# Refill order, split turns, low parts and small loads around the first experts of a two-layer gated block

**Profile.** The page is one execution under the profiler, slowest core; times in us unless marked ns, Lnnn a source line. Parts: engine busy times, 40 slices in busy tenths (PEclk is TensorE's granted clock), DMA queues, the critical chain, the costliest instruction groups (busy, mean ns, idle before and its releaser), DMA issues. The chain is left out here.

```text
span 290.8 us, 6687 instructions; the slowest of 8 cores (286.5 to 290.8 us)
## 1 busy us (share of the span) xinstructions
PE 269.4 (93%) x2723; PEld 221.7 (76%) x2723; DVE 186.8 (64%) x363; ACT 187.8 (65%) x326; POOL 169.0 (58%) x177
## 2 busy tenths in 40 slices
PE   5897999998898799999999999999999789999993
PEld 1675888886687688888888865867777567888882
DVE  3767635999569947465663736688788843764343
ACT  2579767981877568585868567778516846973550
POOL 3009797699789997969599534839445000560000
PEclk9999999999999799999999999999999957999999
DMA  6899597669996486748767570440300000000001
GB/s 163 216 334 210 185 281 231 202 117 281 288 296 241 149 291 169 265 148 219 219 189 246 158 276 2 147 147 22 127 2 0 6 0 0 2 3 0 2 0 37
DMA packets 24971, 42.66 MB, mean 147 GB/s; under 512 B 1842, under 2 KB 17260, under 8 KB 24940
## 3 DMA queue, kind: packets, MB, share of 16 engines
q1 hardware_dynamic: 24784, 42.10, 48.5%
q10 hardware_dynamic: 156, 0.13, 0.1%
HBM read 41.97 MB, written 0.26 MB: 145 GB/s over the span
## 5 line engine op out<-in xcount | busy, mean ns | idle before, releaser
L210 POOL TENSOR_TENSOR g_ws_split<-g_ws_raw,g_ws_split 128x512 bf16<-128x512 f32 x104 | 131.4, 1298 | 77.9 <-ACT g_ws_split L205 62.0
L945 PE MATMUL banks<-g_sh_zt,g_ws_split 128*128 128x256 bf16 x960 | 114.5, 275 | 7.3 <-DVE g_e_hg L1004 5.2
L945 PEld LDWEIGHTS banks<-g_sh_zt,g_ws_split 128*128 128x128 bf16 x960 | 93.8, 99 | 21.0 <-DVE g_e_hg L1004 5.9
L205 ACT ACTIVATE g_ws_split<-g_ws_raw 128x1024 bf16<-128x1024 f32 x72 | 71.9, 1053 | 13.7 <-DMA g_ws_raw<-in_L_ffn_W 11.0
L962 PE MATMUL banks<-g_ws_split,g_e_hg 128*128 128x256 bf16 x576 | 71.0, 275 | 0.1
L962 PEld LDWEIGHTS banks<-g_ws_split,g_e_hg 128*128 128x128 bf16 x576 | 56.8, 99 | 7.7 <-DVE g_kv_kt L587 0.4
L1004 DVE TENSOR_TENSOR g_e_hg<-banks,g_e_hg 128x512 bf16<-128x512 f32 x48 | 33.0, 688 | 41.6 <-ACT g_e_hg L988 41.5
L998 DVE SCALAR_TENSOR_TENSOR banks<-banks,g_eb_col,g_e_acted 128x256 f32<-128x256 f32 x64 | 28.1, 485 | 23.9 <-PE banks L945 23.9
L982 ACT ACTIVATE g_e_acted<-banks,g_eb_col 128x256 f32<-128x256 f32 x64 | 26.8, 472 | 15.9 <-PE banks L945 15.9
L988 ACT ACTIVATE g_e_hg<-banks 128x512 bf16<-128x512 f32 x48 | 28.5, 595 | 12.8 <-DVE banks L998 12.3
L210 DVE TENSOR_TENSOR g_ws_split<-g_ws_raw,g_ws_split 128x2048 bf16<-128x2048 f32 (+1 forms) x11 | 25.4, 2306 | 0.5 <-ACT g_ws_split L205 0.5
(11 more groups left out here) (264 smaller groups left out, 301.0 us busy)
## 6 DMA issues: line engine op xcount, KB each, us to landing
g_ws_raw<-in_L_ffn_W SPq DMA_DIRECT2D x23, 1024.0 KB, 9.3
g_ws_raw<-in_L_ffn_w SPq DMA_DIRECT2D x16, 512.0 KB, 4.5
g_ws_raw<-in_L_xattn_Wkv SPq DMA_DIRECT2D x3, 1024.0 KB, 8.2
g_ws_split<-in_L_xattn_Wkv SPq DMA_DIRECT2D x1, 1024.0 KB, 20.3
g_ws_split<-in_L_ffn_W SPq DMA_DIRECT2D x1, 1024.0 KB, 17.9
g_ws_raw<-in_L_xattn_Wq SPq DMA_DIRECT2D x1, 1024.0 KB, 6.2
g_ws_raw<-in_L_xattn_Wout SPq DMA_DIRECT2D x1, 1024.0 KB, 5.3
dp_ctx<-in_ctx SPq DMA_DIRECT2D x1, 512.0 KB, 4.8
```

Of the source, the lines that this page charges most:

```text
L205: act.activation(self.split[:, i % self.SPLIT, 0, cols], self.source(i)[:, cols], ACT.Copy).then_inc(self.s_high, 1)
L210: low = eng.tensor_tensor(self.split[:, i % self.SPLIT, 1, cols], self.source(i)[:, cols], self.split[:, i % self.SPLIT, 0, cols], ALU.sub ...
L945: mm = pe.matmul(self.S.ps[:, bank, i * T:(i + 1) * T], self.in_weights(which, wp)[:, k, m * P:m * P + P], self.S.zt[:, ap, k, :], start=( ...
```

**Old kernel.**

| | us |
|---|---|
| median of 3 runs | 293.0 (292.75 to 296.61) |
| profiled execution | 292.48 |
| its span, slowest core | 290.8 (the eight: 286.5 to 290.8) |
| TensorE busy | 269.4 (93%) |
| ScalarE, VectorE, GpSimd busy | 187.8, 186.8, 169.0 |
| granted TensorE clock, the eight cores | 0.973 to 0.982 |

**Task.**

```python
def _L0_ffn_ref(x, Wg, bg, W0, b0, W1, b1, W2, b2):       # x: 16 x 128 x 256, hidden 1024, top 2 of 8
    gate_logits = x @ Wg + bg
    top_vals, top_idx = jax.lax.top_k(gate_logits, TOP_K)
    w = jax.nn.softmax(top_vals, axis=-1)
    combine = jnp.sum(jax.nn.one_hot(top_idx, NUM_EXPERTS, dtype=x.dtype) * w[..., None], axis=-2)
    h = jnp.einsum('td,edh->eth', xf, W0) + b0[:, None, :]
    g = jax.nn.silu(jnp.einsum('td,edh->eth', xf, W1) + b1[:, None, :])
    y = jnp.einsum('eth,ehd->etd', h * g, W2) + b2[:, None, :]
    out = jnp.einsum('te,etd->td', combine.reshape(n * s, NUM_EXPERTS), y)

x = x + tanh(g_xattn[0]) * L0_xattn(layernorm(x))
x = x + tanh(g_ffn[0]) * L0_ffn(layernorm(x))
x = x + tanh(g_xattn[1]) * L1_xattn(layernorm(x), ctx)    # kv = context @ Wkv
x = x + tanh(g_ffn[1]) * L1_ffn(layernorm(x))             # latent attention and 8 experts
```

**Modification.** The refill order of the raw places becomes 1, 2, 0, 3. Chunk 4's low part goes from GpSimd to VectorE, in turn 1. The turn in which ScalarE splits a chunk comes from a table, and VectorE takes its low parts one turn later. GpSimd waits, ahead of its next low part, for VectorE's low part of the chunk before. The small loads of the last attention, second attention and second router are issued behind chunks 9 and 10. Constants of GpSimd and VectorE and the gate's small steps move to other turns. Turn 0 runs its high weight passes on both matrices first and its low passes last.

```diff
--- before.py
+++ after.py
@@ -137,6 +137,7 @@
     PIECES = 4
     HALVES = KC // 2
     KEYS, FFN0, VALUES = (0, 4), 1, HALVES + 3 * E
+    REFILL = (1, 2, 0, 3)
     POOL_FIRST = {FFN0: 1, FFN0 + 1: 2, KEYS[0]: 3}
     Q, OUT, FFN1 = VALUES + HALVES, VALUES + HALVES + 1, VALUES + HALVES + 2
     N = FFN1 + E
@@ -170,11 +171,11 @@
 
     def on_vector(self, i):
 
-        return i == self.OUT or any(i == self.expert(e)[2] for e in range(E))
+        return i in (self.KEYS[1], self.OUT) or any(i == self.expert(e)[2] for e in range(E))
 
     def place(self, i):
 
-        return i if i < len(self.places) else (i - len(self.places)) % self.RAW
+        return i if i < len(self.places) else self.REFILL[(i - len(self.places)) % self.RAW]
 
     def source(self, i):
         return self.places[self.place(i)]
@@ -182,7 +183,7 @@
     def load(self, sp, i):
         if i >= len(self.places):
 
-            before = i - (len(self.places) if i < len(self.places) + self.RAW else self.RAW)
+            before = self.place(i) if i < len(self.places) + self.RAW else i - self.RAW
             sp.wait_ge(self.s_high, 2 * (before + 1))
             self.ready(sp, before)
         at = 0
@@ -921,6 +922,25 @@
         return self.S.ps[:, self.UB[n % 2] if self.gated else n % 4, :]
 
 
+    def first_up(self, pe):
+        gate, up, down = self.chunks(0)
+        for wp in (0, 1):
+            for which, bank, done in (gate, self.GB[0], self.s_gate), (up, self.UB[0], self.s_up):
+                if wp == 0:
+                    pe.wait_ge(self.stream.s_high, 2 * (which + 1))
+                else:
+                    self.stream.ready(pe, which)
+                passes = [ap for w, ap in PASSES if w == wp]
+                for i in range(2):
+                    for ap in passes:
+                        for k in range(KD):
+                            last = wp == 1 and ap == passes[-1] and k == KD - 1
+                            mm = pe.matmul(self.S.ps[:, bank, i * T:(i + 1) * T], self.in_weights(which, wp)[:, k, i * P:i * P + P],
+                                           self.S.zt[:, ap, k, :], start=(wp == 0 and i == 0 and ap == passes[0] and k == 0),
+                                           stop=last, skip_group_check=True)
+                if wp == 1:
+                    mm.then_inc(done, 1)
+
     def up(self, pe, n):
         e, mp = divmod(n, self.pairs)
         gate, up, down = self.chunks(e)
@@ -1418,18 +1438,20 @@
         self.wraw = c.sb("wraw", [P, KD, D + 2 * LAT])
         self.braw = c.sb("braw", [1, 2 * D + 2 * LAT])
 
-    def load(self, sp):
+    def load(self, sp, part):
         A, rows = self.A, lambda m: m.rearrange("(k p) c -> p k c", p=P)
-        sp.dma_start(self.wraw[:, :, 0:D], rows(A["L1_ffn_q_w"])).then_inc(self.s_w, 16)
-        sp.dma_start(self.wraw[:, :, D:D + LAT], rows(A["L1_ffn_k_w"])).then_inc(self.s_w, 16)
-        sp.dma_start(self.wraw[:, :, D + LAT:], rows(A["L1_ffn_v_w"])).then_inc(self.s_w, 16)
-        at = 0
-        for name in ("L1_ffn_q_b", "L1_ffn_o_b", "L1_ffn_k_b", "L1_ffn_v_b"):
-            n = A[name].shape[0]
-            sp.dma_start(self.braw[0:1, at:at + n], A[name].rearrange("(a n) -> a n", a=1)).then_inc(self.s_b, 16)
-            at += n
-        sp.dma_start(self.ow[:, :], A["L1_ffn_o_w"][0:LAT, :]).then_inc(self.s_o, 16)
-
+        if part == 0:
+            sp.dma_start(self.wraw[:, :, 0:D], rows(A["L1_ffn_q_w"])).then_inc(self.s_w, 16)
+        if part == 1:
+            sp.dma_start(self.wraw[:, :, D:D + LAT], rows(A["L1_ffn_k_w"])).then_inc(self.s_w, 16)
+            sp.dma_start(self.wraw[:, :, D + LAT:], rows(A["L1_ffn_v_w"])).then_inc(self.s_w, 16)
+        if part == 2:
+            at = 0
+            for name in ("L1_ffn_q_b", "L1_ffn_o_b", "L1_ffn_k_b", "L1_ffn_v_b"):
+                n = A[name].shape[0]
+                sp.dma_start(self.braw[0:1, at:at + n], A[name].rearrange("(a n) -> a n", a=1)).then_inc(self.s_b, 16)
+                at += n
+            sp.dma_start(self.ow[:, :], A["L1_ffn_o_w"][0:LAT, :]).then_inc(self.s_o, 16)
 
     def consts(self, pool):
 
@@ -1703,6 +1725,9 @@
         N0, N1, LAG = ffn0.n, ffn1.n, Experts.LAG
         PER = ffn0.pairs
         AHEAD = Stream.KEYS[1] + 3
+
+        TURN = (0, 1, 2, 2, 3, 4, 5, 6, 8, 9, 10, 12, 13, 14, 16, 17, 18, 20, 21, 22, 23, 24, 25, 26, 27, 28, 29, 30)
+        split_at = lambda i: TURN[i - Stream.FFN0 - 2]
         batch = lambda e: range(AHEAD + 3 * e, AHEAD + 3 * e + 3)
         REST = AHEAD + 3 * E
         COLB = 3
@@ -1722,11 +1747,13 @@
             gate0.load(sp)
             for i in range(1, Stream.N):
                 W.load(sp, i)
-                if i == AHEAD + 4:
+                if i == AHEAD + 2:
+                    la.load(sp, 0)
+                    la.load(sp, 1)
+                if i == AHEAD + 3:
+                    la.load(sp, 2)
                     cross.load(sp)
                     gate1.load(sp)
-                if i == AHEAD + 6:
-                    la.load(sp)
             store(sp, 0)
             sp.wait_ge(s_out, 16 * NT)
 
@@ -1739,19 +1766,19 @@
             W.first_half_low(pool, Stream.FFN0)
             W.first_half_low(pool, Stream.FFN0 + 1)
             W.low(pool, Stream.KEYS[0])
-            for i in range(Stream.KEYS[1], AHEAD):
+            for i in range(Stream.KEYS[1] + 1, AHEAD):
                 W.low(pool, i)
+            cross.consts(pool)
+            la.consts(pool)
             for e in range(E):
                 for i in batch(e):
-                    if not W.on_vector(i):
+                    if W.on_vector(i):
+                        W.ready(pool, i)
+                    else:
                         W.low(pool, i)
-                if e == 0:
-                    cross.consts(pool)
-                if e == 1:
-                    la.consts(pool)
-                if e >= 2:
-                    for n in range(2 * (e - 2), min(2 * (e - 1), la.PIECES)):
-                        la.split_piece(pool, n)
+                    if e >= 2 and i == batch(e)[0]:
+                        for n in range(2 * (e - 2), min(2 * (e - 1), la.PIECES)):
+                            la.split_piece(pool, n)
             pool.wait_ge(nx.s_lo, 1)
             for i in range(REST, REST + 2):
                 W.low(pool, i)
@@ -1787,11 +1814,11 @@
             split(0)
             S.want_table(act, ACT.Sqrt)
             n0.root(act, 0)
+            W.high(act, 1, 0)
             n0.root(act, 1)
-            W.high(act, 1, 0)
+            W.high(act, 1, 1)
             n0.high(act, 0)
             n0.high(act, 1)
-            W.high(act, 1, 1)
             split(2)
             biases.columns(act, COLB)
             act.wait_ge(biases.s_cols, 2)
@@ -1808,12 +1835,9 @@
                     kv.keys_high(act, 2 * (n - 3) + 1)
                 if n == 7:
                     gate0.turned_difference(act)
-                if n < 3:
-                    split(Stream.FFN0 + 2 + n)
-                if 2 <= n < 4 * PER - 1:
-                    split(Stream.KEYS[1] + n)
-                elif n >= 4 * PER and n < N0 and mp < 3:
-                    split(batch(e)[mp])
+                for i in range(Stream.FFN0 + 2, REST):
+                    if split_at(i) == n:
+                        split(i)
 
             S.want_table(act, ACT.Sqrt)
             kv.values_high(act, 0)
@@ -1900,7 +1924,9 @@
                 if n == 1:
                     pe.wait_ge(gate0.s_sub, 1)
                     pe.wait_ge(biases.s_cols, 2)
-                if n < N0:
+                if n == 0:
+                    ffn0.first_up(pe)
+                elif n < N0:
                     ffn0.up(pe, n)
                 if n == 2:
                     kv.keys(pe, 1, 0)
@@ -1916,9 +1942,9 @@
                     pe.wait_ge(kv.s_klo, 4)
                 if n >= 3:
                     ffn0.down(pe, n - LAG)
-                if n == 8:
+                if n == 9:
                     gate0.turn_weights(pe)
-                if n == 10:
+                if n == 11:
                     gate0.biases(pe)
 
             kv.values(pe, 1)
@@ -2031,6 +2057,7 @@
             gate0.shifted(dve)
 
             mine = [i for i in range(Stream.FFN0, REST) if W.on_vector(i)]
+            low_at = lambda i: 1 if i <= Stream.KEYS[1] else split_at(i) + 1
             dve.wait_ge(biases.s_cols, 2)
             for n in range(N0 + LAG + 1):
                 e, mp = divmod(n, PER)
@@ -2041,6 +2068,8 @@
                 if n in (3, 4):
                     kv.keys_low(dve, 2 * (n - 3))
                     kv.keys_low(dve, 2 * (n - 3) + 1)
+                while mine and n >= low_at(mine[0]):
+                    W.low(dve, mine.pop(0))
                 if n in (2, 5):
                     gate0.choose(dve, n // 3)
                 if n in (3, 6):
@@ -2049,18 +2078,17 @@
                     gate0.differ(dve)
                 if n == 7:
                     gate0.two_weights(dve)
-                if n == 9:
```

(12 more changed lines are left out.)

**Forecast.** The prediction took TensorE to bound the first experts, with other engines failing to keep ahead in two places. From 293.0 us it took 1.5 at the start and 6.5 of the 7.6 lost: 285.0 us, range 281.5 to 289.0.

**After the run.** The kernel now needs 1.5% less time.

The kernel after takes 288.48 us (median of 3 runs, 288.40 to 288.61) where the kernel before took 293.0: a ratio of 0.985, with a 95% interval of 0.981 to 0.989. It is 4.5 us faster, clear of the noise and under 2%. Executions of the kernel before that are over 1.5% slower than its fastest ones are left out of the ratios and kept in the medians, so a ratio need not be the quotient of two medians.

A forecast was written before the change was run, and what follows sets the result against it.

The forecast's parts named there:

- TensorE bounds the first experts at 3.93 us a turn, and 7.6 us are lost in turns 7 to 14: First experts: a turn of 24 up and 12 down matmuls takes 3.93 us; turns 7 to 14 lost 7.6 us.
- Late loads stand behind the first of these waits: First experts: ScalarE sat 6.08 us before a chunk's split, a product's high half queued behind; small loads delayed the next chunk.
- Chunks 11 to 18 are split one or two turns later: First experts: later splits, one of the changes on TensorE's path expected together to return about 6.5 of 7.6 us.
- Constants out of turn 12: First experts: moving VectorE's constants, one of the changes expected together to return about 6.5 of 7.6 us.
- High parts first gives back 1.5 of the 1.71 us: Start: TensorE waits 1.71 us for GpSimd's low part of the second gate matrix; the new order returns 1.5 us.
- From 100 us on TensorE is nearly full, so the gain should pass to the end, with 1.1 us for a new wait or two: From 100 us: TensorE busy 40.00 us of 120 to 160, so the gain should pass to the end.
- The way to the other side: dense splits from turn 20 on free the places late, and ScalarE waits for a load in front of a product: From turn 20: 1 us lost in each of ten turns eats the 8.0 us, giving 295 us; slower by over 2% 0.04.

**Why the prediction was right, and where it missed.**

The main cause of the measured 4.5 us (293.0 to 288.5) is that small VectorE instructions, the constants of later stages, no longer stand in turn 12 beside GpSimd's low parts, where TensorE then waited 2.81 us for VectorE in turn 14. Moving these alone, in the kernel before, to a turn where GpSimd is idle gave a ratio of 0.990 (0.983 to 0.997) and took 3.6 us off the mean stretch from turn 4 to the values. Issuing the small loads early alone gave 0.993 (0.988 to 0.999) and 1.4 us. The intervals overlap; it is the stretches, and the wait that is gone on all eight cores, that rank the two. How much of the 6.3 us that VectorE spent there was waiting for GpSimd was not run apart. The same instructions, counted from the rows of after with the held subtraction at 0.16 us, come to some 2.9 us (an estimate).

- *TensorE bounds the first experts at 3.93 us a turn, and 7.6 us are lost in turns 7 to 14.* Right. They took 40.53 us before and 32.82 after; all 7.7 us came back, more than the 6.5 forecast.
- *Late loads stand behind the first of these waits.* Not behind the first. ScalarE's 6.08 us in front of a load ended at 72.33 us, when the 1.11 us wait of turn 9 was over (70.66). Behind turn 9 stood VectorE: two of the gate's small steps took 1.09 and 1.02 us beside a GpSimd run, on all eight cores, and 0.17 us in after, where none is under way. With the small loads early alone the 1.11 us went on five cores, because GpSimd's run began later there; on four of the five ScalarE waited 2.0 to 3.0 us for a load. Late loads do stand behind the waits of turns 10 and 12, 0.84 and 0.48 us on the slowest core; of its 5.2 us, 3.9 stand behind VectorE's small steps beside GpSimd. With the small loads late again in the kernel after, no core waits in turns 9 to 12.
- *Chunks 11 to 18 are split one or two turns later.* By the table in the diff it is one to three turns, three for chunks 17 and 18. No run tried the table alone.
- *Constants out of turn 12.* Named as one item among several; it was the largest. The wait of turn 14, 2.81 us on the slowest core, and the lower clock behind it went with them.
- *High parts first gives back 1.5 of the 1.71 us.* Twice too much: 0.73 us, since the last four matmuls of turn 0 still wait 1.00 us for GpSimd's low part. With the first turn as before the kernel took 0.990 (0.987 to 0.992) of before instead of 0.985 (0.981 to 0.989).
- *From 100 us on TensorE is nearly full, so the gain should pass to the end, with 1.1 us for a new wait or two.* This is the step that missed most. The prediction followed what left turn 12 and not where it went. The second attention's constants went to turn 21, against another unbroken run of eight low parts. A subtraction of 64x1 took 5.97 us instead of 0.16, TensorE waited 2.29 us in turn 23, and turns 22 to 24 lost 4.1 us with the slower clock behind it on the slowest core. With the constants in turn 23 ahead of VectorE's own low part, for which GpSimd sits waiting, the subtraction took 0.15 us and the kernel 286.64 us, 0.980 (0.976 to 0.984) of before. The mean stretch from turn 4 to the values fell by 1.7 us, and that of the slowest core from 115.6 to 113.3, just over half of the 4.1 us that the gap had cost there. The rest met the next hold, 5.64 us for VectorE's low part of chunk 25, and 1.5 us of TensorE's time in turn 28.
- *The way to the other side: dense splits from turn 20 on free the places late, and ScalarE waits for a load in front of a product.* ScalarE did wait for loads there, 0.9 to 6.2 us in all by core, but no wait of TensorE in after comes from it. The 0.5 us of turn 28 on four cores stands behind VectorE: its low part of chunk 25 took 4.68 us on these four, held to the end of a GpSimd run, and 3.0 to 3.9 on the others. Only with the constants in turn 23 did ScalarE's stop before a load, 4.6 us on core 2, reach TensorE: 0.88 us there in turn 29, and 0.5 us on cores 1 and 4.

The account on the slowest core of each: start 0.4, turns 0 to 3 0.7, turn 4 to the values 3.8 (7.7 gained in turns 7 to 14, 0.2 in turn 4, 4.1 lost in turns 22 to 24), and 0.8 given back behind them, makes 4.1 us of span. The 285.0 us forecast missed the measured 288.5 by this new wait. Its range of 281.5 to 289.0 held the time by 0.5 us, and the gain of over 2%, to which it gave 0.76, did not come. That the time lies in the range owes something to luck: 1.2 us more than forecast came back in turns 7 to 14, against 0.8 less in turn 0 and the 4.1 lost.

The Trainium skill, "SBUF — State Buffer", section "Who interferes with whom", says that a VectorE instruction with two SBUF inputs contends with a GpSimd instruction that reads SBUF, and that tensor_scalar can do so in its 2-port modes. The traces agree on which forms are held: the 64x1 subtraction of two SBUF tensors and the 128x256 f32 tensor_scalar are (5.97 and 5.46 us), while the one-tensor 64x1 form (0.21 us) is not. The section also says that whoever issues first has the port pair for the whole instruction. Here the measurement goes further: VectorE was held over some five GpSimd instructions of 1.12 us, to the end of the run.

What stays open: why VectorE is let in between two GpSimd instructions in some places and held to the end of the run in others. It got in in turn 12 of before (0.92 to 1.24 us each), and in after too the gate's small steps took 0.81 to 1.08 us beside the run from 53.98 to 62.94 us; in turn 21 of after it did not. What GpSimd's new waits for VectorE's low parts bring by themselves was not tried, nor were the refill order and the table of splits.

**What to carry to other kernels.**

Before VectorE work is moved, look at what GpSimd does at its new place: a small instruction with two SBUF inputs (64x1, 5.97 us), or an f32 tensor_scalar of 256 columns (5.46 us), can be held for the rest of a GpSimd run, and everything behind it in program order with it. The place that was safe here is where GpSimd waits for VectorE itself, just ahead of the instruction that releases it. And a gap that is closed ahead of a full stretch brings its whole size only if what was moved out of it is followed to its new place. The longest stop of an engine need not be what a wait stands behind: compare when the stop ends with when the wait ends, and look at what the engine that ended the wait did just before.

**What the runs showed of the hardware that was not expected.**

- A VectorE subtraction of 64x1 that takes 0.15 us alone took 5.97 us beside eight back-to-back GpSimd instructions, and ended within 0.02 us of their end, on all eight cores (5.97 to 5.99 us).
- VectorE instructions that take one of two inputs from PSUM (the product's low half) or write to it (the product) took 0.69 us and, for two, 0.88 us beside the same runs as elsewhere.
- A large VectorE low part (128x2048, 2.28 us alone) took 5.64 us when a GpSimd run was under way. GpSimd is the one that loses when VectorE is ahead: in the kernel before VectorE's low part starts at 111.89 us and takes its 2.28, and the run of eight that starts at 112.59 takes 10.40 us; in after, where GpSimd waits for VectorE first, such a run takes 8.95. And VectorE is not always held: in turn 9 of before its low part began 2.2 us into a GpSimd run and took 2.28 us, and the four instructions of that run took 6.66 us, where four take 4.50 elsewhere.
- With the small loads late again, two cores of one die had a granted clock of 0.81 over 9 us (153 to 162 us) in which TensorE was busy for all 9.00 us, and a turn took 4.72 us there instead of 3.93; their last wait lay 25 us ahead of it. The two other cores of that die had 1.00. The Trainium skill, "TensorE: Matmul & The Clock Gate", Part 1, tells of a limit of 13/16 of the clock (0.81) that takes a whole die: the level agrees, that the whole die has it does not.
- The 2.3 us wait of turn 23 is the same on all cores of after, but the granted clock of 120 to 140 us is 0.91 on four of them and 1.00 on the other four.
